# A graph network layer with a gated update on one core: V turned in the rows' PSUM bank in two halves, maxima scanned ahead of sums, and a new order of calls on VectorE, ScalarE and TensorE

## The chip, the cores and the metric

The kernel runs on one core of one Trainium2 chip. The metric is the device time in microseconds (us) of one execution of the whole program. The engines are called by the names of the profile: PE (TensorE, with PEld for its weight loads), DVE (VectorE), ACT (ScalarE), POOL (GpSimd), SP (SyncE, which only issues DMAs here).

## The reference

There are 100,000 nodes with 64 channels, and 25,000 edges sorted by the node they end in. Cut to what matters:

```python
h0 = maximum(layernorm(x), 0)
m = h0 @ weight[0]
ea = (edge_attr[:, :3] @ W_e + b_e) * ew                       # ew = edge_attr[:, 3:4]
h = concat([m[dst] * ew, m[src] * ew, ea]) @ W_pre + b_pre     # one message per edge
mean, mean_sq = segment_sum(h) / deg, segment_sum(h * h) / deg # segments: edges with the same dst
mn, mx = segment_min(h), segment_max(h)
std = sqrt(relu(mean_sq - mean * mean) + 1e-5)
agg = concat([mean, mn, mx, std])
out = concat([m, agg, agg * amp, agg * amp * att]) @ W_post + b_post
gi, gh = out @ W_ih.T + b_ih, h0 @ W_hh.T + b_hh
r, z = sigmoid(i_r + h_r), sigmoid(i_z + h_z)
n = tanh(i_n + r * h_n)
return x + (1 - z) * n + z * h0
```

A node without an edge needs only its own row. So the kernel computes every node as if it had no edge ("rows"), and the nodes that have edges once more ("edges"), and writes those results over the first ones.

## The kernel before

The work is cut into 25 blocks. A block is 4,096 rows of nodes, in four chunks of 1,024 (the last block has two chunks), and 1,024 edges, in two halves of 512 (the last has one half). One call of `step(i)` on each engine handles the rows of block i, the aggregation of the edges of block i, the gated update of the edges of block i-1 (called p, "old"), and the preparation of block i+1 (called n, "new"). Steps 1 to 23 have the same form on each engine. An engine does its calls in the order in which `step` writes them. Between engines there are only semaphores: each call waits for counts of others and raises its own.

The rows of a chunk c go this way: ACT normalizes them (`scale_rows`, eight instructions), PE transposes them into the PSUM bank TIN (`rows_in`), ACT copies TIN into HT (`take_h`), PE multiplies with the gate weights into GATE (`gates`, four matrices), ACT applies the sigmoids (`gate_r`, `gate_z`), DVE forms T and U (`reset_n`, `input_n`), ACT applies the tanh (`gate_n`), DVE forms ZH and ZN (`keep_old`, `take_new`), PE turns both back and sums them in TOUT (`rows_out`), and DVE adds x (`add_x`). When all four chunks are in OUT, SP stores them.

The edges of a block go this way: POOL gathers two rows of x for each edge (`gather`: 16 indirect DMAs, one per tile of 128 edges and per end of the edge, into one of four buffers XG). DVE takes their statistics (`edge_stats`, eight instructions, after all 16 gathers have landed), centres and scales them into V (`centre_edges`, `weights`, `weighted`). PE transposes V (`turn_v`), into the two PSUM banks EP, and ACT copies it into VTS (`take_v`). PE makes the messages in EP (`messages`), and ACT writes them and their squares to H. DVE runs a scan of sums over H and a scan of maxima over EP (`scan`, L699 and L702), the segments being marked in the tile SEG, which SP loads for each block. Then follow `means`, `variances`, `variances_up` and the root of the variances. PE projects the aggregates (`post`), DVE scales them (`post_scaled`, `post_sum`), PE turns them and makes the gates of the edges in EP (`turn_ho`, `edge_gates`), and DVE mixes the result into DG (`edge_mix_less`, `edge_mix_times`, `edge_mix_plus`).

POOL's step k is `finish(k-2)`, one TENSOR_TENSOR into RES that waits for the mix of block k-2, which is the end of DVE's step k-1; then ten gathers of block k+2, eight indirect DMAs that write RES to the output (`scatter`), and the last six gathers of block k+2. Block k+2 is looked at by `edge_stats` in DVE's step k+1.

DVE's step starts with these calls (L758), before the change:

```python
reset_n(i, 0); input_n(i, 0); add_x(p, 3); keep_old(i, 0); take_new(i, 0)
scan(i, 0); scan(i, 1); keep_h(i); reset_n(i, 1); edge_stats(n); input_n(i, 1); row_stats(n, 0)
```

Of the kernel before, what the change touches and what calls it, by code (L numbers as in the profile page):

```python
# [29 lines left out]
P = 128  # L30
# [4 lines left out]
CHUNKS = 4  # L35
# [76 lines left out]
def gnn_kernel(nc, x, gidx, keys, key_b, attr_r, by_row, by_channel, biases, b_pre, deg_hist, ident, out):  # L112
# [4 lines left out]
    with ctx:  # L117
# [193 lines left out]
        def _(sp):  # L311
# [243 lines left out]
        def _(dve):  # L555
# [130 lines left out]
            def scan(i, h, of=EP):  # L686
                if h >= halves_of(i):
# [3 lines left out]
                dve.wait_ge(q["qk_evac"], i.times(2, h + 1))  # L691
                dve.wait_ge(q["seg_loaded"], i.times(16, 16))
                wait(dve, q["sums_scanned"], i.times(2, h))
# [3 lines left out]
                s0 = 0.0 if first else S[:, before:before + 1]  # L697
                m0 = -BIG if first else MX[i.par if h else 1 - i.par][:, before:before + 1]
                dve.tensor_tensor_scan(S[:, cols], KEEP_B[:, cols], H[:, cols], s0, ALU.mult, ALU.add)\  # L699
                    .then_inc(q["sums_scanned"], 1)  # L700
# [3 lines left out]

            def means(i):

                dve.wait_ge(q["scan_done"], i.times(2, halves_of(i)))
# [50 lines left out]
            def step(i, new=True, old=True):  # L758
# [15 lines left out]
                input_n(i, 1)  # L774
                if new:
                    row_stats(n, 0)
                keep_old(i, 1)
                take_new(i, 1)
                if old:
                    post_scaled(p)  # L780
                if new:
                    row_stats(n, 1)
                if old:
                    post_sum(p)
                means(i)
                if new:
                    row_stats(n, 2)
                reset_n(i, 2)
                variances(i)
                input_n(i, 2)  # L790
                variances_up(i)
                if old:
                    edge_reset_n(p, 0)
                keep_old(i, 2)
                if old:
                    edge_input_n(p, 0)
                if new:
                    row_stats(n, 3)
                add_x(i, 0)
                if new:  # L800
                    centre_edges(n)
                    rstd(n)
                    shifts(n)
                take_new(i, 2)
                if new:
                    weights(n)
                if old:
                    edge_reset_n(p, 1)
                    edge_input_n(p, 1)
                add_x(i, 1)  # L810
                if new:
                    weighted(n)
                reset_n(i, 3)
# [754 lines left out]
```

## Time and profile before

| | us |
|---|---|
| median of 3 runs | 935.91 (935.36 to 937.05) |
| the profiled execution | 935.87 |
| its span, first to last instruction | 934.0 |
| one step in the middle of the program | 35.00 |
| busy in the span: DVE / PE / ACT / POOL | 840.4 / 805.1 / 779.0 / 659.9 |

The program has a head (block 0 and the tables, up to about 79 us), 23 steps of 35.0 us each, and a tail of about 50 us. The granted clock of TensorE is 1.00 in all the steps in the middle (the upper of its two levels). The busy time of an engine counts the duration of its instructions. Instructions of DVE that don't wait overlap a little: one of 0.68 us starts 0.60 us after the one before it. So the distance from start to start, and not the duration, tells how fast an engine goes. DMA-issuing instructions of POOL are shown with a duration, and with 0.30 us between them.

### The profile page before, as it was taken

The numbers are of one execution on the slowest core, as the hardware profiler recorded it, in microseconds if no ns is written. First come the engines' busy times: TensorE is split into PE (matmuls) and PEld (weight loads), VectorE is DVE, ScalarE is ACT, GpSimd is POOL, SyncE is SP. The second block draws the span as 40 slices with busy tenths as digits, with TensorE's granted clock in tenths as the row PEclk, the third lists the DMA queues.
The fourth block names the chain that finished last, engine by engine and source line by source line (L and its number), as shares of the span: only waits on it lengthen the run. The fifth ranks groups of instructions, "written<-read, shape, count | busy, mean of one in ns | idle before, by whom it ended". The sixth has DMA issues, their size and how long they took to land. (4 is left out here: it accounts for less than half of the span.)

```text
span 934.0 us, 13455 instructions
## 1 busy us (share of the span) xinstructions
PE 805.1 (86%) x3753; PEld 503.3 (54%) x3801; DVE 840.4 (90%) x1694; ACT 779.0 (83%) x1618; POOL 659.9 (71%) x641
## 2 busy tenths in 40 slices
PE   3838889999999999999999999999999999999970
PEld 2424565565565565565565565565565565565650
DVE  6887999999999999999999999999999999999860
ACT  3886888988988988988988988988988988989850
POOL 7787477777777777777777777777777777762144
PEclk9969999999999999999999999999999999999995
DMA  4723254254254254254354354254254354352210
GB/s 156 193 83 120 77 188 127 90 186 127 93 188 129 92 189 128 94 190 128 97 188 129 96 188 128 100 185 129 99 186 128 100 186 128 100 183 89 101 74 25
DMA packets 46220, 121.77 MB, mean 130 GB/s; under 512 B 14790, under 2 KB 17932, under 8 KB 40130
## 3 DMA queue, kind: packets, MB, share of 16 engines
q1 hardware_dynamic: 26894, 102.01, 31.8%
q0 software_dynamic: 18816, 18.07, 8.1%
q10 hardware_dynamic: 436, 0.83, 0.2%
q8 instruction: 31, 0.51, 0.2%
q14 instruction: 43, 0.35, 0.1%
HBM read 82.24 MB, written 39.86 MB: 131 GB/s over the span
## 5 line engine op out<-in xcount | busy, mean ns | idle before, releaser
L440 POOL DMA_INDIRECT XG<-in_x,GIDX x392 | 405.7, 1035 | 120.2 <-issue 112.7
L1361 PE MATMUL GATE<-HT,DW 128*128 128x512 f32 x784 | 368.5, 608 | 17.9 <-ACT HT L1061 16.1
L1061 ACT ACTIVATE XN<-X,SHIFT,RSTD 128x64 f32<-128x64 f32 x784 | 270.2, 434 | 4.7 <-DVE SHIFT L618 4.1
L455 POOL DMA_INDIRECT out<-RES,FIRST_SIDX x196 | 211.3, 1078 | 73.0 <-issue 58.3
L1361 PEld LDWEIGHTS GATE<-HT,DW 128*128 128x128 f32 x784 | 138.7, 192 | 174.6 <-issue 97.3
L1061 ACT ACTIVATE NN<-U,DB 128x512 f32<-128x512 f32 x98 | 71.1, 726 | 66.8 <-DVE U L656 66.6
L1424 PE MATMUL EP<-SW,HOT 128*128 128x256 f32 x384 | 98.5, 379 | 1.2
L606 DVE BATCH_NORM_STATS2 STATS<-X 128x6 f32<-128x128 f32 x392 | 85.9, 285 | 6.4 <-DMA X<-in_x 6.4
L1370 PE MATMUL TOUT<-ID,ZH 128*128 128x128 f32 x392 | 60.6, 277 | 29.3 <-DVE OUT L683 29.3
L647 DVE SCALAR_TENSOR_TENSOR T<-GATE,DB,SR 128x512 f32<-128x512 f32 x98 | 73.1, 746 | 12.7 <-ACT SR L1061 11.4
L1370 PEld LDWEIGHTS TOUT<-ID,ZH 128*128 128x128 f32 x392 | 45.3, 141 | 71.5 <-issue 66.7
L1424 PEld LDWEIGHTS EP<-SW,HOT 128*128 128x128 f32 x384 | 73.2, 191 | 13.4 <-issue 0.3
L450 POOL TENSOR_TENSOR RES<-DG,XG 128x512 f32<-128x512 f32 (+1 forms) x25 | 31.1, 1246 | 69.6 <-DVE DG L756 69.6
L1061 ACT ACT_TABLE_LOAD x57 | 73.1, 1283 | 4.0 <-issue 3.1
L656 DVE TENSOR_TENSOR U<-T,GATE 128x512 f32<-128x512 f32 x98 | 67.2, 685 | 9.0 <-DVE T L647 1.0
L1401 PE MATMUL EP<-ROWP,MST 128*128 128x128 f32 x384 | 74.8, 276 | 0.0
L1402 PE MATMUL EP<-ROWP,MX 128*128 128x128 f32 x384 | 74.2, 275 | 0.0
L1061 ACT ACTIVATE GATE<-GATE,DB 128x512 f32<-128x512 f32 x98 | 63.6, 649 | 6.0 <-PE GATE L1361 5.4
L672 DVE SCALAR_TENSOR_TENSOR ZN<-GATE,NN 128x512 f32<-128x512 f32 x98 | 67.0, 684 | 1.4 <-ACT NN L1061 1.4
L699 DVE TENSOR_TENSOR_SCAN S<-SEG,S,H 128x512 f32<-128x512 f32 x48 | 61.1, 1272 | 7.5 <-ACT H L1061 7.3
L1061 ACT ACTIVATE SR<-GATE,DB 128x512 f32<-128x512 f32 x98 | 66.8, 681 | 1.2 <-PE GATE L1361 0.9
L665 DVE TENSOR_TENSOR ZH<-HT,GATE 128x512 f32<-128x512 f32 x98 | 66.5, 678 | 0.3 <-ACT GATE L1061 0.3
(193 smaller groups left out, 1350.9 us busy)
## 6 DMA issues: line engine op xcount, KB each, us to landing
SEG<-seg_rows SPq DMA_DIRECT2D x25, 1536.0 KB
out<-OUT SPq DMA_DIRECT2D x24, 1024.0 KB, 5.0
X<-in_x SPq DMA_DIRECT2D x23, 1024.0 KB
parked<-RES SPq DMA_DIRECT2D x25, 256.0 KB
XG<-in_x,GIDX POOLq DMA_INDIRECT x392
out<-RES,FIRST_SIDX POOLq DMA_INDIRECT x196
ATT<-attr_rows SPq DMA_DIRECT2D x75, 30.0 KB
X<-in_x SPq DMA_DIRECT2D x3, 512.0 KB, 8.1
```

Source lines behind the costliest of these rows:

```text
L440: pool.indirect_dma_start(XG[b.slot][:, t, w, :], None, x, bass.IndirectOffsetOnAxis(GIDX[:, at:at + 1], 0)).then_inc(gathered[b.slot], 16)
L455: pool.indirect_dma_start(out, bass.IndirectOffsetOnAxis(index[:, at + t:at + t + 1], 0), results[:, t, :], None, bounds_check=bound, oob_ ...
L606: last = dve.bn_stats(STATS[:, k, :, :].rearrange("p w k -> p (w k)"), X[b.par][:, 2 * k:2 * k + 2, :].rearrange("p g c -> p c g"))
L647: making("t", stt(T[:, :], GATE[:, 2, :], DB[:, 2:3], SR[c % 2][:, :], ALU.add, ALU.mult))
L656: tt(U[c % 2][:, :], T[:, :], GATE[:, 3, :], ALU.add).then_inc(q["t_u"], 1)
L672: stt(ZN[c % 2][:, :], GATE[:, 1, :], 1.0, NN[c % 2][:, :], ALU.subtract, ALU.mult, reverse0=True)\
L1061: return act.activation(out_, in_, func, **kw)
L1361: mm(GATE[:, g, :], DW[:, g, :], HT[c % 2][:, :], start=True, stop=True).then_inc(q["gates_done"], 1)
L1370: last = mm(TOUT[:, P * k:P * k + P], part[c % 2][:, P * k:P * k + P], ID[:, :], is_transpose=True, start=part is ZH and k == 0, stop=part ...
L1401: mm(to[:, t, :], sums_of(b)[:, cols], OW1[:, 0:P], start=True, stop=False)
L1402: last = mm(to[:, t, :], MX[b.par][:, cols], OW2[:, 0:P], start=False, stop=True)
L1424: last = mm(to[:, t, :], HOT[:, cols], SW[:, :], start=False, stop=t % 2 == 1, skip_group_check=True)
```

## The change

There is no new computation. The parts are these.

1. `turn_v` and `take_v` are cut into halves. PE now turns V into the bank TIN, which the rows use too, one half (four transposes) at a time. A half must be copied out by ACT before the next half, or the next chunk of rows, is written to TIN (`turned_copied`). The wait for EP (`gru_u`) moves from `turn_v` to `messages`.
2. `scan` is cut into `scan_max` and `scan_sum`, which are called apart. Waits that stood for "both scans are done" are adjusted: `means` and ACT's `messages` wait for the sums, `post` waits for `qk_evac` and the maxima, and SP's `load_segments` waits for the maxima and the means.
3. The calls of `step` get a new order on DVE, ACT and PE.

```diff
             def load_segments(b):
...
+                wait(sp, q["scan_done"], b.times(2))
                 wait(sp, q["means_ready"], b.times(1))
...
+            def scan_sum(i, h):
+                if h >= halves_of(i):
+                    return
+
+                cols = slice(HALF * h, HALF * h + HALF)
+                first = h == 0 and i.j is None and i.off == 0
+                before = EB - 1 if h == 0 else HALF - 1
+                s0 = 0.0 if first else S[:, before:before + 1]
+                dve.wait_ge(q["seg_loaded"], i.times(16, 16))
+                dve.wait_ge(q["qk_evac"], i.times(2, h + 1))
+                wait(dve, q["sums_scanned"], i.times(2, h))
+                dve.tensor_tensor_scan(S[:, cols], KEEP_B[:, cols], H[:, cols], s0, ALU.mult, ALU.add)\
+                    .then_inc(q["sums_scanned"], 1)
+
             def means(i):
 
-                dve.wait_ge(q["scan_done"], i.times(2, halves_of(i)))
+                dve.wait_ge(q["sums_scanned"], i.times(2, halves_of(i)))
...
                 keep_old(i, 0)
-                take_new(i, 0)
-                scan(i, 0)
-                scan(i, 1)
-                keep_h(i)
-                reset_n(i, 1)
                 if new:
                     edge_stats(n)
+                take_new(i, 0)
+                scan_sum(i, 0)
+                scan_max(i, 0)
+                reset_n(i, 1)
+                scan_max(i, 1)
                 input_n(i, 1)
+                scan_sum(i, 1)
+                keep_h(i)
...
-            def take_v(i):
-                halves_out(i, VTS, q["vt_done"], q["qk_done"], q["vt_copied"], halves_of(i))
+            def take_v(i, h):
+                if h >= halves_of(i):
+                    return
+                act.wait_ge(q["vt_done"], i.times(2, h + 1))
+                wait(act, q["qk_done"], i.times(2))
+                act_on(VTS[:, HALF * h:HALF * h + HALF], TIN[:, :], ACT.Copy).then_inc(q["vt_copied"], 1)
...
+            def turned_copied():
+                if rows_turned[0]:
+                    pe.wait_ge(q["td_copied"], rows_turned[0])
+                if halves_turned[0]:
+                    pe.wait_ge(q["vt_copied"], halves_turned[0])
...
-            def turn_v(i):
+            def turn_v(i, h):
+                if h >= halves_of(i):
+                    return
                 pe.wait_ge(q["norm_done"], i.times(1, 1))
-                wait(pe, q["gru_u"], i.next(-2).times(2, 2))
-                tiles_turned(V, q["vt_done"], tiles_of(i))
+                turned_copied()
+                halves_turned[0] += 1
+                for t in range(TH):
+                    last = tr(TIN[:, P * t:P * t + P], V[:, TH * h + t, :], ID[:, :])
+                last.then_inc(q["vt_done"], 1)
...
-                pe.wait_ge(q["vt_copied"], i.times(2, halves_of(i)))
+                wait(pe, q["gru_u"], i.next(-2).times(2, 2))
+                pe.wait_ge(q["vt_copied"], i.times(2, h + 1))
```

What stands in a row on DVE at the start of a step in the middle, before (T and U are those of `reset_n` and `input_n`, S and MX the two scans, HO `keep_h`, XG0 the gathered rows of the next block):

```order
L656 TENSOR_TENSOR U0<-T,GATE 128x512
L683 TENSOR_TENSOR OUT<-X0,TOUT 128x512
L665 TENSOR_TENSOR ZH0<-HT0,GATE 128x512
L672 SCALAR_TENSOR_TENSOR ZN0<-GATE,NN0 128x512
L699 SCALAR_TENSOR_TENSOR S<-SEG,S,H 128x512
L702 SCALAR_TENSOR_TENSOR MX1<-SEG,MX0,EP 128x512
L699 SCALAR_TENSOR_TENSOR S<-SEG,S,H 128x512
L702 SCALAR_TENSOR_TENSOR MX1<-SEG,MX1,EP 128x512
L637 SCALAR_TENSOR_TENSOR HO1<-EC,RSTD 128x8x64
L647 SCALAR_TENSOR_TENSOR T<-GATE,DB,SR1 128x512
L585 BN_STATS STATS<-XG0 128x6 x8
L656 TENSOR_TENSOR U1<-T,GATE 128x512
```

And after the change, at the same place of DVE's program:

```order
L657 TENSOR_TENSOR U0<-T,GATE 128x512
L684 TENSOR_TENSOR OUT<-X0,TOUT 128x512
L666 TENSOR_TENSOR ZH0<-HT0,GATE 128x512
L586 BN_STATS STATS<-XG0 128x6 x8
L673 SCALAR_TENSOR_TENSOR ZN0<-GATE,NN0 128x512
L713 SCALAR_TENSOR_TENSOR S<-SEG,S,H 128x512
L699 SCALAR_TENSOR_TENSOR MX1<-SEG,MX0,EP 128x512
L648 SCALAR_TENSOR_TENSOR T<-GATE,DB,SR1 128x512
L699 SCALAR_TENSOR_TENSOR MX1<-SEG,MX1,EP 128x512
L657 TENSOR_TENSOR U1<-T,GATE 128x512
L713 SCALAR_TENSOR_TENSOR S<-SEG,S,H 128x512
L638 SCALAR_TENSOR_TENSOR HO1<-EC,RSTD 128x8x64
```

The statistics of the next block's gathered rows (BN_STATS) moved from behind the scans and T to the fourth place, and T and U of chunk 1 now stand between the scans.

PE at the end of a step and the start of the next, before (TIN the bank of the rows, V the edges, TOUT the rows turned back):

```order
L1350 MATMUL TIN<-ID,XN1 128x128 x4
L1376 MATMUL EP<-ID,V 128x128 x8
L1361 MATMUL GATE<-HT0,DW 128x512 x4
L1370 MATMUL TOUT<-ID,ZH1 128x128 x4
L1370 MATMUL TOUT<-ID,ZN1 128x128 x4
L1392 MATMUL EP<-VTS,QW 128x512
```

And after, at the same place of PE's program:

```order
L1381 MATMUL TIN<-ID,XN1 128x128 x4
L1401 MATMUL TOUT<-ID,ZH0 128x128 x4
L1401 MATMUL TOUT<-ID,ZN0 128x128 x4
L1418 MATMUL TIN<-ID,V 128x128 x4
L1392 MATMUL GATE<-HT0,DW 128x512 x2
L1418 MATMUL TIN<-ID,V 128x128 x4
L1392 MATMUL GATE<-HT0,DW 128x512 x2
L1401 MATMUL TOUT<-ID,ZH1 128x128 x4
L1401 MATMUL TOUT<-ID,ZN1 128x128 x4
L1429 MATMUL EP<-VTS,QW 128x512
```

The eight transposes of V became two groups of four in the bank TIN, each behind a copy by ACT, with two of the four gate products between them.

The rest of DVE's new order, by its calls: `keep_old(1)`, `take_new(1)`, `row_stats(0)`, `post_scaled`, `means`, `post_sum`, `reset_n(2)`, `row_stats(1)`, `variances`, `input_n(2)`, `variances_up`, `row_stats(2)`, `row_stats(3)`, `add_x(0)`, `keep_old(2)`, `take_new(2)`, `edge_reset_n(0)`, `rstd`, `edge_input_n(0)`, `shifts`, `centre_edges`, `weights`, `weighted`, `add_x(1)`, `reset_n(3)`, `input_n(3)`, `edge_reset_n(1)`, `keep_old(3)`, `edge_input_n(1)`, `add_x(2)`, `edge_mix_less`, `take_new(3)`, `edge_mix_times`, `edge_mix_plus`. POOL's order is unchanged.

## Rows read from the trace of the kernel before

**Rows 1.** Windows: one step in the middle; busy us and count by engine.

```profile
core 0: us, PE busy (x) PEld busy (x) DVE busy (x) ACT busy (x) POOL busy (x), PEclk, DMA share, GB/s
499.47:534.47 35.00, 32.30 (x154) 20.20 (x155) 33.34 (x67) 31.14 (x67) 26.52 (x25) 1.00 0.43 137
```

**Rows 2.** Timeline, DVE, that step: start, duration, engine, line, operation, idle before.

```profile
502.22 1.28 DVE L699 TENSOR_TENSOR_SCAN S<-SEG,S,H 128x512 f32<-128x512 f32 x1 [0.27 <-ACT H L1061]
...
504.59 1.26 DVE L699 TENSOR_TENSOR_SCAN S<-SEG,S,H 128x512 f32<-128x512 f32 x1
...
506.94 0.69 DVE L637 SCALAR_TENSOR_TENSOR HO<-EC,RSTD 128x512 f32<-128x512 f32 x1
508.00 0.75 DVE L647 SCALAR_TENSOR_TENSOR T<-GATE,DB,SR 128x512 f32<-128x512 f32 x1 [0.37 <-ACT SR L1061]
508.67 1.66 DVE L585 BATCH_NORM_STATS2 STATS<-XG 128x6 f32<-128x128 f32 x8
510.23 0.68 DVE L656 TENSOR_TENSOR U<-T,GATE 128x512 f32<-128x512 f32 x1
...
514.78 1.22 DVE L711 TENSOR_TENSOR MST<-S,SEG 128x1024 f32<-128x1024 f32 x1
...
517.88 1.22 DVE L716 TENSOR_TENSOR MST<-MST,M 64x1024 f32<-64x1024 f32 x1 [0.42 <-ACT M L1061]
519.13 0.69 DVE L656 TENSOR_TENSOR U<-T,GATE 128x512 f32<-128x512 f32 x1
519.85 0.69 DVE L721 TENSOR_SCALAR MST<-MST 64x1024 f32<-64x1024 f32 x1
...
527.24 1.22 DVE L631 SCALAR_TENSOR_TENSOR V<-EC,RW 128x1024 f32<-128x1024 f32 x1
528.38 0.74 DVE L647 SCALAR_TENSOR_TENSOR T<-GATE,DB,SR 128x512 f32<-128x512 f32 x1
529.26 0.69 DVE L656 TENSOR_TENSOR U<-T,GATE 128x512 f32<-128x512 f32 x1
...
530.46 0.69 DVE L745 TENSOR_TENSOR DG<-HO,NG 128x512 f32<-128x512 f32 x1
```

**Rows 3.** Timeline, POOL: a row of the head, then that step.

```profile
112.33 1.27 POOL L450 TENSOR_TENSOR RES<-DG,XG 128x512 f32<-128x512 f32 x1 [11.79 <-DVE DG L756]
...
498.16 1.26 POOL L450 TENSOR_TENSOR RES<-DG,XG 128x512 f32<-128x512 f32 x1 [1.20 <-DVE DG L756]
499.69 0.96 POOL L440 DMA_INDIRECT XG<-in_x,GIDX  x1 [0.27 <-POOL RES L450]
...
502.21 0.94 POOL L440 DMA_INDIRECT XG<-in_x,GIDX  x1 [0.30 <-issue]
...
504.70 1.90 POOL L440 DMA_INDIRECT XG<-in_x,GIDX  x1 [0.30 <-issue]
...
518.46 1.50 POOL L455 DMA_INDIRECT out<-RES,FIRST_SIDX  x1 [0.30 <-issue]
520.26 1.13 POOL L455 DMA_INDIRECT out<-RES,FIRST_SIDX  x1 [0.30 <-issue]
...
528.13 1.15 POOL L440 DMA_INDIRECT XG<-in_x,GIDX  x1 [0.30 <-issue]
...
530.83 1.13 POOL L440 DMA_INDIRECT XG<-in_x,GIDX  x1 [0.30 <-issue]
533.16 1.26 POOL L450 TENSOR_TENSOR RES<-DG,XG 128x512 f32<-128x512 f32 x1 [1.20 <-DVE DG L756]
```

**Rows 4.** Timeline, all engines, at the second sums scan of an earlier step.

```profile
294.57 0.94 POOL L440 DMA_INDIRECT XG<-in_x,GIDX  x1 [0.30 <-issue]
294.60 1.26 DVE L699 TENSOR_TENSOR_SCAN S<-SEG,S,H 128x512 f32<-128x512 f32 x1
```

**Rows 5.** DMA queue of POOL in the window 532.5:533.2: packets, MB, share.

```profile
q0 software_dynamic: 32, 0.03, 21.8%
```

**Rows 6.** Timeline, ACT, that step, around its longest wait.

```profile
510.95 0.72 ACT L1061 ACTIVATE NN<-U,DB 128x512 f32<-128x512 f32 x1 [2.50 <-DVE U L656]
```

More of the change, by code:

```diff
@@ L684, in add_x, with scan_max @@
                    TOUT[:, :], ALU.add).then_inc(q["out_done"], 1)
-            def scan(i, h, of=EP):
+            def scan_max(i, h, of=EP):
                 if h >= halves_of(i):
@@ L791, in step @@
                 variances_up(i)
+                if new:
+                    row_stats(n, 2)
+                    row_stats(n, 3)
+                add_x(i, 0)
+                keep_old(i, 2)
+                take_new(i, 2)
                 if old:
                     edge_reset_n(p, 0)
-                keep_old(i, 2)
+                if new:
+                    rstd(n)
                 if old:
@@ L998, in _ @@
             take_new(b0, 3)
-            scan(b0, 0)
+            scan_max(b0, 0)
+            scan_max(b0, 1)
             rstd(b1)
             shifts(b1)
-            scan(b0, 1)
+            scan_sum(b0, 0)
+            scan_sum(b0, 1)
             means(b0)
@@ L1029, in last_step @@
                 post_sum(p)
-                scan(i, 0, TOUT)
+                scan_max(i, 0, TOUT)
+                scan_sum(i, 0)
                 means(i)
@@ L1162, in messages @@
                 act.wait_ge(q["qk_done"], i.times(2, h + 1))
-                wait(act, q["scan_done"], i.next(-1).times(2, h + 1))
+                wait(act, q["sums_scanned"], i.next(-1).times(2, h + 1))
                 cols = slice(HALF * h, HALF * h + HALF)
@@ L1259, in _ @@
             gate_n(b0, 2)
-            take_v(b0)
+            take_v(b0, 0)
+            take_v(b0, 1)
             gate_r(b0, 3)
@@ L1346, in rows_in @@
                 pe.wait_ge(q["xn_scaled"], i.times(CHUNKS, c + 1))
-                wait(pe, q["td_copied"], i.times(CHUNKS, c))
+                turned_copied()
+                rows_turned[0] += 1
                 for k in range(4):
@@ L1396, in post @@
                 pe.wait_ge(q["std_ready"], b.times(1, 1))
-                if scans is not None:
+                if scans is None:
+                    pe.wait_ge(q["scan_done"], b.times(2, halves_of(b)))
+                else:
+                    pe.wait_ge(q["qk_evac"], scans.times(2, halves_of(scans)))
                     pe.wait_ge(q["scan_done"], scans.times(2, halves_of(scans)))
@@ L1441, in step @@
                     edge_gates(p, 0)
-                rows_out(i, 0)
                 gates(i, 3, (0, 2))
+                rows_out(i, 1)
+                gates(i, 3, (3, 1))
                 if old:
                     edge_gates(p, 1)
-                rows_out(i, 1)
-                gates(i, 3, (3, 1))
+                if new:
+                    rows_in(n, 0)
                 rows_out(i, 2)
                 if new:
-                    rows_in(n, 0)
-                    turn_v(n)
+                    turn_v(n, 0)
                     gates(n, 0, (0, 2))
+                    turn_v(n, 1)
                     gates(n, 0, (3, 1))
@@ L1470, in _ @@
             gates(b0, 3)
-            turn_v(b0)
+            turn_v(b0, 0)
+            turn_v(b0, 1)
             rows_out(b0, 2)
@@ L1487, in last_step @@
             def last_step(i, p):
-                pe.wait_ge(q["vt_copied"], i.times(2, halves_of(i)))
+                pe.wait_ge(q["gru_u"], i.next(-2).times(2, 2))
                 post(p, None)
@@ L1496, in last_step @@
                 edge_gates(p, 0)
+                pe.wait_ge(q["qk_evac"], i.times(2, 1))
                 pe.wait_ge(q["scan_done"], i.times(2, 1))
```

80 lines of the change are left out of this document (37 added, 43 removed).

## The prediction

> **What bounds the kernel now.** I looked at one step in the middle first, because 23 steps of 35.0 us make 805 of the 935.9 us. The window of one step [rows 1] shows DVE busy for 33.34 of 35.00 us, PE for 32.30, ACT for 31.14. So DVE sets the pace. Second, DVE's timeline in that step [rows 2]: it sits idle three times, 0.27 us for H, 0.37 for SR, 0.42 for the squares of the means, all three from ACT. Third, POOL. The window calls it busy for 26.52 us, which looks like slack, but its timeline [rows 3] shows one wait for another engine in the whole step: 1.20 us for DG, ahead of RES. The other gaps are the 0.30 us between two indirect DMAs. From RES at 498.16 to the end of that row of work at 533.16 - 1.20 = 531.96 are **33.80 us**. So POOL is the second bound, 1.2 us behind DVE.
>
> What the reader is to see in [rows 3] are the long DMA issues. One takes 0.94 to 0.97 us as a rule, but 1.90, 1.50, 1.13, 1.15 and 1.13 here. Beside them in [rows 2] stands each time a DVE instruction with two inputs in SBUF, and the issue ends 0.86 us after that one ends: L716 ends at 519.10, the issue at 519.96; L721 at 520.54 and 521.39; V at 528.46 and 529.28; DG at 531.15 and 531.96. The issue at 504.70 began 0.11 us after the scan of S (504.59) and ended 2.01 us after the scan's start. But the issue at 502.21, 0.01 us ahead of the other scan of S (502.22), took 0.94, and so did one 0.03 us ahead of a scan [rows 4]. So whichever of the two starts first goes on, and a DMA issue that starts during such a DVE instruction is held to its end. The instructions of this kind are the two scans of S, HO of `keep_h`, MST, L716, L721, EC, V and the three of DG, some 11 us in a step. T, U, ZH, ZN, the scans of MX and `add_x` read PSUM and don't hold POOL.
>
> The Trainium skill (SBUF — State Buffer, Who interferes with whom) describes a port pair that DVE and GpSimd share as an exclusive lock, but says that a tensor_tensor takes only its read side, while descriptor generation is taken (inferred there) to need the write side, so that only the tensor_scalar would hold it up. L716 and DG are tensor_tensor, and the trace shows both holding POOL (0.86 us, as above): here the measurement decides.
>
> **The change, part by part.** DVE has the same instructions, in other places. The three idle times (1.06 us) go if ACT keeps up, and with each some 0.09 us of lost overlap (T at 508.00 lasts 0.75, yet BN starts 0.67 later) [rows 2]. Of dependent neighbours, T and U stay together twice (0.88 us from start to start, against 0.67), the drain around L716 and L721 stays (L716 to U 1.25 us), and UG no longer follows TG directly (about 0.1 us). Sum: 1.06 + 0.27 + 0.1 = 1.4, so DVE alone would need **33.6 us** for a step.
>
> V through TIN: the copies and transposes are as many as before. PE and ACT have 2.7 and 3.9 us of idle time in a step [rows 1]. I followed the three lists of calls through a step of 33.6 us with these distances; ACT's long wait for U (2.50 us) [rows 6] shrinks to under 1 us, and the tightest places are `add_x(p, 3)` (late by about 0.1 us) and `post_scaled` (just in time). So this part costs 0 to 0.2 us, hidden by the idle time of PE and ACT; without that cover it is a rival, below. Maxima earlier, SP's added wait: the segments are loaded after `means` anyway, so 0.
>
> **`edge_stats(n)` moves ahead.** This is where a new wait comes. Today it starts 6.45 us behind the first scan of S (508.67 and 502.22) [rows 2]; in the new order it ends one instruction ahead of that scan, so it starts 2.16 us ahead of it (1.56 for itself, 0.60 for ZN). The gathers that it needs are the last things in POOL's step before. The last issue starts at 530.83 and ends at 531.96 [rows 3], and its packets (32, all of them) moved between 532.5 and 533.2 [rows 5], so it lands **1.25 us** after its issue, at 533.2. Today `edge_stats` comes at 508.67 + 35.00 = 543.67: 10.5 us of cover. In the new order it would come at 502.22 + 33.6 - 2.16 = 533.7, with 0.5 us of cover, and less, as the addition into DG that lets POOL begin its step (RES) now stands last in DVE's step, behind which T starts at once. If POOL's step is longer than DVE's, POOL works without a pause from then on and DVE waits for it, here.
>
> How long is POOL's step in the new order? Without stalls it is 1.53 (RES to the first gather [rows 3]) + 16 x 1.245 (502.21 to 504.70 is two of them) + 8 x 1.285 = 31.7 us; 33.8 - 31.7 = 2.1 us are stalls now. Now I lay POOL's row against DVE's, with 0 at the start of `edge_stats`. DVE, by the distances of [rows 2] (`edge_stats` 1.56, an instruction of 512 columns 0.60, a scan 1.18, T 0.67): first S at 2.16, second S at 6.95 to 6.99, HO 8.1, MST 11.3, L716 14.6 to 15.8, L721 16.6 to 17.3, EC 21.9 to 23.1, V 23.2 to 24.4, DG 28.3, 29.5 and 30.2 to 30.9. POOL: last gather issued at -1.25, RES, gathers at 0.28, 1.55, 2.80. The third starts inside S and ends at 2.16 + 2.01 = 4.17. Then 4.48, 5.73, **6.97**. If that sixth gather starts ahead of the second S, it ends at 7.9. The next is held by HO to 9.6, then 9.9, 11.2, 12.4 (held to 13.4 by MST's end); writes at 13.7, 15.0 (held by L716 to 16.7), 17.0 (by L721 to 18.1), 18.4, 19.7, 21.0, 22.3 (by EC to 24.0), 24.3 (by V to 25.3); gathers at 25.6, 26.8, 28.1, 29.35, 30.6 (by the last DG to 31.75), 32.05, ending at 33.0. Plus 1.25 to land: the next `edge_stats` starts at **34.25**. That is POOL's step, more than DVE's 33.6, and it covers the small waits of DVE above.
>
> The sum against the profiled execution of 935.87 us, which is the median within 0.04: the first three steps go at DVE's pace, since POOL is ahead after the head (its first RES waits 11.79 us for DG [rows 3]), 3 x 1.4 = 4.2 us. Twenty steps at 34.25: 20 x 0.75 = 15.0 us. In the head V's halves cost up to 1.3 us, but POOL's gathers of block 2 are late there too, and `edge_stats` now waits for them, so I take 0, with 1.5 either way; the tail has the same chain of POOL, 0 within 1. 935.9 - 19.2 = **916.7 us**.
>
> **The rivals.**
>
> (a) The sixth gather starts behind the second S. It is at 6.97, the scan at 6.95 to 6.99: the trace can't tell. It holds 0.01 and 0.03 us ahead as free, 0.11 us behind as held [rows 2 to 4]. If it is held to 8.1, everything behind it comes one DMA issue (1.25 us) later, and the step is **35.5 us**: longer than now. Then 935.9 - 4.2 + 20 x 0.5 = **941.7 us**, slower. From an order that lets DVE start S first by a few hundredths of a us, this decides. For it: POOL's stalls would be 3.8 us against 2.1 now. Against: in two of three close meetings POOL was ahead and free.
>
> (b) POOL doesn't bind: gathers land early enough, the stalls fall well, or DVE's instructions with two SBUF inputs don't hold it as I read. Then DVE's 33.6 us is the step: 935.9 - 23 x 1.4 = **903.7 us**, rounded 904. Against: it would need POOL's stalls to stay at 1.9 us in a denser DVE step. By the rule of the Trainium skill's page named above, only L721 would hold POOL, POOL's step would be about 31.9 us, and the time this same 904.
>
> (c) PE and ACT don't keep up: rows and V share TIN, a copy lies between each two groups of transposes, and PE's `rows_in(1)` and `gates(1)` wait for ACT. If DVE loses another 0.6 us beyond POOL's cover, half of what it waits for ACT today, the step is 34.8 and the time 935.9 - 4.2 - 20 x 0.2 = **927.7 us**. For it: the two tight places. Against: the idle times of [rows 1].
>
> (d) The change doesn't do what it says, and all sits at 35.0: I see no way, since DVE's waits at the scans are parted from their sources; it has the share near no change.
>
> **How the numbers follow.** Forecast 0.45; (a) 0.24; (b) 0.13; (c) 0.15; near no change 0.03. Faster by over 0.2% (1.9 us, about what a measurement of this kernel can tell from no change) is forecast, (b) and nearly all of (c): 0.72. Slower is (a) and a remainder: 0.25. The range must reach from (b) to (a), as leaving out (a) alone would leave out more than 0.2: 904 to 942. The likeliest case by itself spans 34.1 to 34.4 us a step, 912 to 921.
>
> **What would show it.** In the profile after: the period of the steps (34.25, 35.5 or 33.6); DVE idle ahead of L586, the `edge_stats`, for 0.5 us or more with a gather or DMA as releaser, and POOL without its wait for DG ahead of RES; a long gather issue at the first S; at the second S the sixth gather ahead of it (forecast) or 1.99 us long (a). If DVE waits for ACT or PE instead, it is (c). If POOL keeps a wait for DG, (b). The prediction is wrong if the stalls fall otherwise, since each that comes or goes moves the step by up to 1.25 us.

## The result, and the profile after

| | us | against before |
|---|---|---|
| before, run beside it | 936.48 median (935.36 to 938.26) | |
| after | **957.07** median (955.80 to 959.23) | 1.022, 95% interval 1.0192 to 1.0249: slower; whether by over 2%, the interval leaves open |
| after, the profiled execution | 959.23, its span 957.5 | |

The forecast was 916.7 us, its range 904 to 942. The time lies above both. The page of the changed kernel, its share of busy time and, from its list of the costliest groups, the one of `edge_stats`:

```profile
PE 808.7 (84%) x3801; PEld 517.1 (54%) x3801; DVE 834.1 (87%) x1694; ACT 781.1 (82%) x1618; POOL 692.2 (72%) x641
...
L586 DVE BATCH_NORM_STATS2 STATS<-XG 128x6 f32<-128x128 f32 x196 | 40.7, 280 | 54.3 <-DMA XG<-in_x,GIDX 54.3
```

DVE has 6 us less of busy time than before (840.4), so its instructions overlap a little better. But it now stands idle for 54.3 us in front of `edge_stats` alone. That wait is larger than the whole loss of 20.6 us. The span less the wait, 957.5 - 54.3 = 903.2 us, is only an estimate of what is left without it; the experiments below measure that. POOL's busy time rose from 659.9 to 692.2 us with the same instructions, so it was held more. The waits of the changed kernel, those of these two engines (what is waited for, us in total, times, longest):

```profile
POOL RES L451 <- DVE DG L767: 61.8, 10, 14.4
DVE STATS L586 <- DMA XG<-in_x,GIDX: 54.3, 14, 7.6
```

Before, POOL waited for DG once in every step [rows 3]. Now it does so ten times in the whole run, and in the other steps it has no pause at all. DVE's timeline shows how the 54.3 us are spread; here are the `edge_stats` of several steps, a last DG, a first scan of S and two second ones (start, duration, and in brackets the idle time ahead and its releaser):

```profile
185.57 1.67 DVE L586 BATCH_NORM_STATS2 STATS<-XG 128x6 f32<-128x128 f32 x8 [0.62 <-DMA XG<-in_x,GIDX]
...
192.52 1.28 DVE L713 TENSOR_TENSOR_SCAN S<-SEG,S,H 128x512 f32<-128x512 f32 x1
...
215.70 0.69 DVE L767 TENSOR_TENSOR DG<-DG,NG 128x512 f32<-128x512 f32 x1
...
226.84 1.66 DVE L586 BATCH_NORM_STATS2 STATS<-XG 128x6 f32<-128x128 f32 x8 [7.59 <-DMA XG<-in_x,GIDX]
...
515.06 1.66 DVE L586 BATCH_NORM_STATS2 STATS<-XG 128x6 f32<-128x128 f32 x8
...
517.22 1.27 DVE L713 TENSOR_TENSOR_SCAN S<-SEG,S,H 128x512 f32<-128x512 f32 x1
...
521.99 1.28 DVE L713 TENSOR_TENSOR_SCAN S<-SEG,S,H 128x512 f32<-128x512 f32 x1
...
549.27 1.66 DVE L586 BATCH_NORM_STATS2 STATS<-XG 128x6 f32<-128x128 f32 x8 [0.24 <-DMA XG<-in_x,GIDX]
```

Of the 14 waits seven are short (5.3 us together), one stands in the head (6.38), and six are long, one in every third or fourth step: five of 7.5 us and one of 5.00, 42.6 us together. The steps that don't wait are short, 549.27 - 515.06 = 34.2 us. The timeline of POOL, for the same two places (the gathers are L441):

```profile
184.02 1.28 POOL L451 TENSOR_TENSOR RES<-DG,XG 128x512 f32<-128x512 f32 x1
...
192.57 1.98 POOL L441 DMA_INDIRECT XG<-in_x,GIDX  x1 [0.30 <-issue]
...
218.77 0.94 POOL L441 DMA_INDIRECT XG<-in_x,GIDX  x1 [0.30 <-issue]
219.74 1.27 POOL L451 TENSOR_TENSOR RES<-DG,XG 128x512 f32<-128x512 f32 x1
...
258.13 1.27 POOL L451 TENSOR_TENSOR RES<-DG,XG 128x512 f32<-128x512 f32 x1 [3.55 <-DVE DG L767]
...
515.18 0.94 POOL L441 DMA_INDIRECT XG<-in_x,GIDX  x1 [0.31 <-issue]
516.43 0.94 POOL L441 DMA_INDIRECT XG<-in_x,GIDX  x1 [0.30 <-issue]
517.68 1.57 POOL L441 DMA_INDIRECT XG<-in_x,GIDX  x1 [0.30 <-issue]
519.55 0.94 POOL L441 DMA_INDIRECT XG<-in_x,GIDX  x1 [0.30 <-issue]
520.80 0.94 POOL L441 DMA_INDIRECT XG<-in_x,GIDX  x1 [0.30 <-issue]
522.04 1.97 POOL L441 DMA_INDIRECT XG<-in_x,GIDX  x1 [0.30 <-issue]
```

The gather that meets the second scan of S starts 0.05 us behind it (522.04 and 521.99; 192.57 and 192.52) and lasts 1.97 and 1.98 us. In each of the 21 steps from 124 to 849 us this gather starts 0.05 to 0.20 us behind the scan and lasts 1.83 to 2.05 us. POOL's step without a pause is 219.74 - 184.02 = 35.72 us, against 33.7 for DVE (measured below). So POOL falls behind. From the end of DVE's last DG to the start of RES it is 0.84 us, then 2.10, then 3.35 in three steps in a row (the last is 219.74 - 215.70 - 0.69). At 3.35 the last gather of a step, 218.77, comes behind something else, which the timeline of the DMA issues of SP shows:

```profile
218.67 0.34 SPq L378 DMA_DIRECT2D out<-OUT  x1
219.06 0.43 SPq L353 DMA_DIRECT2D X<-in_x  x1
```

These are the store of the rows and the load of the next ones, 1 MB each. The DMA queues by windows of one us (q0 is POOL's, q1 is SP's; packets, MB, share) tell what becomes of the gather. In the window 220 to 221, and in each up to 225, the queue of POOL has no packet:

```profile
q1 hardware_dynamic: 48, 0.39, 98.8%
```

And in the window 225 to 226:

```profile
q1 hardware_dynamic: 91, 0.35, 88.8%
q0 software_dynamic: 32, 0.04, 11.2%
```

The windows behind that have 65 and 69 packets of q0, the backlog. `edge_stats` starts at 226.84, **7.1 us** after the issue ended at 219.71, where [rows 5] had 1.25. While it waits, POOL goes on and gets ahead again; the next RES waits 3.55 us for DG, and the lag starts anew. The windows of the step before the long wait and of the step with it, busy us and counts by engine:

```profile
184.00:219.00 35.00, 32.61 (x158) 20.81 (x157) 33.78 (x68) 31.74 (x66) 27.70 (x25) 1.00 0.42 134
219.00:254.00 35.00, 27.79 (x127) 18.41 (x125) 27.07 (x57) 24.58 (x51) 27.69 (x26) 0.90 0.42 136
```

PE, DVE and ACT lose 5 to 7 us each in the second, POOL nothing. PE's granted clock falls to 0.90, that is, the lower of the two levels for a part of it.

### The profile page after: what moved, and what is told of

Read it like the earlier page. It is cut to its first block and busy times, and to the rows that moved or that the text cites. A ratio compares the mean times of both kernels' runs of the same rounds, so it can differ in the third digit from the quotient of the medians.

```text
span 957.5 us, 13604 instructions
## 1 busy us (share of the span) xinstructions
PE 808.7 (84%) x3801; PEld 517.1 (54%) x3801; DVE 834.1 (87%) x1694; ACT 781.1 (82%) x1618; POOL 692.2 (72%) x641
## 5 line engine op out<-in xcount | busy, mean ns | idle before, releaser
L441 POOL DMA_INDIRECT XG<-in_x,GIDX x392 | 419.4, 1070 | 120.4 <-issue 110.5
L1392 PE MATMUL GATE<-HT,DW 128*128 128x512 f32 x784 | 373.3, 608 | 47.1 <-DVE ZN L673 31.4
L456 POOL DMA_INDIRECT out<-RES,FIRST_SIDX x196 | 230.4, 1176 | 71.7 <-issue 58.6
L1392 PEld LDWEIGHTS GATE<-HT,DW 128*128 128x128 f32 x784 | 141.0, 193 | 190.3 <-issue 110.4
L607 DVE BATCH_NORM_STATS2 STATS<-X 128x6 f32<-128x128 f32 x392 | 83.3, 279 | 6.2 <-DMA X<-in_x 5.5
L586 DVE BATCH_NORM_STATS2 STATS<-XG 128x6 f32<-128x128 f32 x196 | 40.7, 280 | 54.3 <-DMA XG<-in_x,GIDX 54.3
L1401 PEld LDWEIGHTS TOUT<-ID,ZH 128*128 128x128 f32 x392 | 48.5, 146 | 72.2 <-issue 71.9
L1381 PE MATMUL TIN<-ID,XN 128*128 128x128 f32 x392 | 62.9, 285 | 19.9 <-ACT XN L1076 19.9
L1381 PEld LDWEIGHTS TIN<-ID,XN 128*128 128x128 f32 x392 | 46.3, 144 | 43.9 <-ACT XN L1076 33.0
```

Of the source, the lines that this page charges most:

```text
L441: pool.indirect_dma_start(XG[b.slot][:, t, w, :], None, x, bass.IndirectOffsetOnAxis(GIDX[:, at:at + 1], 0)).then_inc(gathered[b.slot], 16)
L456: pool.indirect_dma_start(out, bass.IndirectOffsetOnAxis(index[:, at + t:at + t + 1], 0), results[:, t, :], None, bounds_check=bound, oob_ ...
L607: last = dve.bn_stats(STATS[:, k, :, :].rearrange("p w k -> p (w k)"), X[b.par][:, 2 * k:2 * k + 2, :].rearrange("p g c -> p c g"))
L1381: last = tr(TIN[:, P * k:P * k + P], XN[i.par][:, g:g + 2, :].rearrange("p g c -> p (g c)"), ID[:, :])
L1392: mm(GATE[:, g, :], DW[:, g, :], HT[c % 2][:, :], start=True, stop=True).then_inc(q["gates_done"], 1)
L1401: last = mm(TOUT[:, P * k:P * k + P], part[c % 2][:, P * k:P * k + P], ID[:, :], is_transpose=True, start=part is ZH and k == 0, stop=part ...
```

## The experiments

The theory after this reading had two causes in a row. First, POOL's step is too long because a gather is held behind the second scan of S. Second, once POOL lags, its last gather goes into the queues behind 2 MB of SP's and lands 7 us late. The rivals: that PE or ACT don't keep up with the new order and the DMA wait is only where it shows; that the statistics ahead are bad by themselves; that V in TIN is the loss. Each experiment was timed against the kernel before, on the same chip; its median was 936.0 beside the first four, 936.4 beside the others.

### Half of the gathers

```diff
-                    for w in range(2):
+                    for w in range(2 if b.off < 4 else 1):
...
```

> The changed kernel with 8 gathers a block in place of 16 from block 4 on: the second row of each edge (the one of its source) is left out and keeps what an earlier block put there, so the output is not the reference's; all else has the same instructions. Theory (POOL's row of DMA issues sets the step, through the gathers that edge_stats waits for): POOL's step loses 8 x 1.25 = 10 us, edge_stats no longer waits, and DVE's own pace remains, 33.6 us a step: 902 to 906 us. Rival (PE and ACT don't keep up with V in the rows' bank): nothing changes on them, so the time stays above 945 us.

909.54 us (909.15 to 910.22), ratio 0.9724 (0.9708 to 0.974). The step is 33.71 us. The waits of POOL:

```profile
POOL RES L451 <- DVE DG L767: 231.2, 24, 14.4
```

POOL now waits in every step, and DVE waits for no gather in the middle. Apart from the count that `edge_stats` waits for, lowered to match, nothing was changed on PE, ACT or DVE, so those engines do keep up at 33.71, and the 47.5 us come from the gathers. The time lies 3.5 us above the expected range; DVE's own step of 33.7 in place of 33.6 makes 2.5 us of that, and the rest was not taken apart.

### SP's store waits for the gathers

```diff
                 sp.wait_ge(q["out_done"], i.times(CHUNKS, chunks_of(i)))
+                if i.off + 2 < BLOCKS:
+                    g = i.next(2)
+                    sp.wait_ge(gathered[g.slot], g.turn(16 * 2 * TILES) - 16 * 2 * (TILES - tiles_of(g)))
```

> The changed kernel; SP waits for the 16 gathers of block k+2 before it issues the 1 MB store of OUT (and the 1 MB load of X behind it) of step k. Theory (some gathers are issued behind the store and the load and then land 7 us late instead of 1.2): the waits of 7.6 us ahead of edge_stats go, what remains is POOL's step without a pause, 35.7 us: 948 to 952 us, with the waits ahead of edge_stats all alike and under 3 us. Rival (the landing has nothing to do with the store and the load): the long waits stay and the time is 957 us or more.

947.93 us (942.49 to 949.4), ratio 1.0117 (1.008 to 1.0154), 9.1 us less than after. Its waits, and the last gather of a step with the `edge_stats` that waits for it, from the timeline:

```profile
DVE STATS L589 <- DMA XG<-in_x,GIDX: 33.4, 20, 2.2
```

```profile
219.98 0.95 POOL L444 DMA_INDIRECT XG<-in_x,GIDX  x1 [0.30 <-issue]
220.95 1.27 POOL L454 TENSOR_TENSOR RES<-DG,XG 128x512 f32<-128x512 f32 x1
222.41 0.69 DVE L589 BATCH_NORM_STATS2 STATS<-XG 128x6 f32<-128x128 f32 x3 [1.97 <-DMA XG<-in_x,GIDX]
222.47 0.35 SPq L381 DMA_DIRECT2D out<-OUT  x1
```

With the store behind the gather (222.47), the gather lands 222.41 - 220.93 = 1.48 us after its issue, and no wait is over 2.2 us. This shows the second cause: what made it 7 us was the order of the two in the queues. But DVE now waits some 2 us in nearly every step, and POOL's lag stays at 3.35 or less. The steps are 35.6 to 36.1 us, POOL's own. The collision is the smaller part of the loss, and the held gather the larger. (SP's wait moves the store and the load together, so which of the two keeps the gather back stays open.)

### The statistics back behind `take_new(i, 1)`

```diff
                 keep_old(i, 0)
-                if new:
-                    edge_stats(n)
                 take_new(i, 0)
...
                 if new:
+                    edge_stats(n)
                     row_stats(n, 0)
```

> The changed kernel with one call moved back: edge_stats(n) stands behind take_new(i, 1), about 9 us later in the step than in the change. Theory: the gathers have 9 us more to land; POOL, whose step is 35.7 us against DVE's 33.6, falls behind by some 2 us a step until this cover is used up, after 4 to 6 steps, and only then DVE waits: 920 to 940 us. Rival (moving edge_stats ahead is the whole loss, POOL's row of issues is none): 902 to 906 us. Rival (PE and ACT): 945 us or more.

921.97 us (919.67 to 922.25), ratio 0.9847 (0.9828 to 0.9865). No gather is waited for, and the lag is 0.85 in nearly every step. The step is 34.37 us, since DVE has new waits:

```profile
DVE S L713 <- ACT H L1075: 10.1, 20, 1.2
DVE T L648 <- PE GATE L1391: 6.4, 23, 1.2
```

In the changed order the statistics, 1.57 us, stood ahead of both. They had covered what DVE waits for here. So the place that made the DMA wait has a worth of its own, some 12 us.

### All 16 gathers ahead of the writes

```diff
-            FIRST = 5
+            FIRST = 8
```

> The changed kernel with one number changed on POOL: all 16 gathers of block k+2 are issued ahead of the 8 writes of block k-2, in place of 10 ahead and 6 behind. POOL's row of work is as long as before. Theory: the last gather is issued some 10 us earlier in POOL's step, so DVE waits only when POOL has fallen behind by 12 us or more, after 6 or more steps: 910 to 930 us. Rival (only POOL's throughput counts, and 24 issues a step are 24 issues): 945 to 957 us.

940.44 us (938.77 to 943.32), ratio 1.0058 (1.0038 to 1.0077). The expectation missed by 10 us. The waits:

```profile
DVE STATS L586 <- DMA XG<-in_x,GIDX: 33.4, 9, 7.5
```

The last gather is now early, so several steps pass without a wait, but POOL's whole step is still longer than DVE's (35 to 37 us). The lag grows to 14.4 us over some eight steps, until it reaches the gathers all the same. Cover for the last gather doesn't help an engine whose total is too long; it only puts the wait off.

### One instruction between: ZH of chunk 1 ahead of the second scan of S

```diff
                 input_n(i, 1)
+                keep_old(i, 1)
                 scan_sum(i, 1)
                 keep_h(i)
-                keep_old(i, 1)
```

This was run first together with SP's wait from above:

> e2 with one call of DVE moved: keep_old(i, 1) (ZH, which reads PSUM) stands ahead of scan_sum(i, 1) in place of behind keep_h, so the second scan of S starts 0.6 us later. Theory (a DMA issue of POOL is held by a DVE instruction with two SBUF inputs only if it starts behind it): the gather that now starts 0.05 us behind the second S and is held 1.0 us starts ahead of it; the held time of the gathers behind changes too, and POOL's step without a pause goes from 35.65 to 34.3 us, as laid out in the prediction's walk: 918 to 928 us. Rival (the order of two starts does not matter, the load of both is the same): POOL's step stays within 0.2 us and the time at 945 to 950 us.

912.12 us (910.4 to 913.05), ratio 0.9731 (0.9708 to 0.9754), 6 us below the expected range, as the step is 33.7 us and not the 34.3 taken from the prediction's walk. Then alone:

> Kernel after with one call moved: ZH of chunk 1 stands ahead of the second scan of sums instead of behind HO. It shifts the second scan by 0.6 us against POOL's gathers, and nothing else. Theory (the sixth gather of a step is held by the second scan of S, POOL's step is 35.7 for that reason, POOL lags until its last gather falls behind SP's store and load and lands 7 us late): that gather starts ahead of the scan, POOL's step falls to 33.7 to 34.3 us, the lag doesn't grow past 1.5 us, no wait for a gather over 1 us is left, and the time is 905 to 918 us. Rival (the collision with the store and load has a cause of its own and the hold at the second scan only adds to it): waits of 6 to 8 us stay, some of them, and the time is over 930 us. Rival two (DVE's order is at fault and not POOL): within 3 us of 957.

**908.90 us** (907.98 to 909.2), ratio 0.9695 (0.9677 to 0.9713). One call of 0.6 us, moved by two places, takes 48 us off the changed kernel. The timelines of DVE and of POOL around the second scan:

```profile
495.15 0.67 DVE L666 TENSOR_TENSOR ZH<-HT,GATE 128x512 f32<-128x512 f32 x1
495.75 1.27 DVE L713 TENSOR_TENSOR_SCAN S<-SEG,S,H 128x512 f32<-128x512 f32 x1
496.95 0.66 DVE L638 SCALAR_TENSOR_TENSOR HO<-EC,RSTD 128x512 f32<-128x512 f32 x1
```

```profile
495.35 0.94 POOL L441 DMA_INDIRECT XG<-in_x,GIDX  x1 [0.30 <-issue]
496.60 1.18 POOL L441 DMA_INDIRECT XG<-in_x,GIDX  x1 [0.30 <-issue]
```

The gather of 495.35 is 0.40 us ahead of the scan and lasts 0.94; the next is held by 0.24 and not by 1.03. POOL's step is 33.7 us, its lag is never over 0.85 in the middle, and no `edge_stats` in the middle waits. The time is as low as with half of the gathers, so POOL no longer costs anything. With SP's wait in addition the time is 3.2 us higher: without a lag there is no collision, and the wait only holds the store and the load back.

### HO ahead instead, the statistics back

To the kernel with the statistics back, this was added:

```diff
                 keep_old(i, 0)
+                keep_h(i)
                 take_new(i, 0)
...
                 scan_sum(i, 1)
-                keep_h(i)
```

> e3 (edge_stats moved back) with keep_h(i) moved from behind the second sums scan to ahead of take_new(i, 0), where DVE in e3 waits 0.23 us for H and 0.23 us for a gate product. Theory: these waits are filled, DVE's pace goes from 34.37 to about 33.8 us; POOL's step (34.4 us or more) then is the longer one, and POOL falls behind within its cover of 9 us: 908 to 918 us. Rival (POOL already sets the 34.37 us of e3): the time stays at 920 to 924 us.

908.96 us (908.18 to 909.63), ratio 0.9704 (0.9683 to 0.9724), steps of 33.77 us. It gets to the same time in another way: HO, 0.6 us, gives ACT the time for H, and the wait of 10.1 us for it is gone. POOL's lag grows to 4.60 us in the second half of the run, and no statistics wait for it. Then both together, HO ahead, the statistics back and ZH ahead:

> The experiment with the statistics behind ZN of chunk 1 and HO ahead of ZN of chunk 0, and with ZH of chunk 1 ahead of the second scan of sums as well. That experiment took 908.96 us at DVE's own pace of 33.7 us. Theory (POOL no longer binds there, so taking another hold from it gives nothing): 906 to 910 us, steps of 33.6 to 33.8 us. Rival (POOL's remaining lag of up to 4.6 us still costs something): 903 to 906 us.

921.74 us (919.28 to 924.03), ratio 0.9835 (0.9807 to 0.9864). Theory and rival of this run both missed by more than 10 us. The waits point to the reason:

```profile
DVE ZH L666 <- ACT GATE L1075: 10.0, 24, 0.5
...
DVE T L648 <- PE GATE L1391: 5.3, 19, 1.2
```

With the statistics behind, DVE reaches T and ZH of chunk 1 earlier, and ZH now waits for ACT's sigmoid in every step, 0.4 us. From the last DG to that T it is 7.16 us here (490.31 to 497.47, with a wait in it) and 7.82 in the kernel with ZH ahead and the statistics ahead (518.81 to 526.63). Behind the scan ZH had 1.2 us of cover. So the two cures don't add up. That moving ZH ahead is free only while the statistics stand ahead of it is the reading of these waits.

### V turned in EP, as before

To the kernel with ZH ahead, this was added:

```diff
...
-                turned_copied()
-                halves_turned[0] += 1
+                wait(pe, q["gru_u"], i.next(-2).times(2, 2))
                 for t in range(TH):
-                    last = tr(TIN[:, P * t:P * t + P], V[:, TH * h + t, :], ID[:, :])
+                    last = tr(EPT[:, TH * h + t, :], V[:, TH * h + t, :], ID[:, :])
...
```

ACT's `take_v` copies from EP to match. V is still turned in halves.

> The experiment with ZH of chunk 1 ahead of the second scan of sums, with part 1 of the change undone in its place: V is turned in EP, as in the kernel before, in halves, and PE waits for the last U of the edges before it does so. Read against that experiment, run beside it, it prices V in TIN. Theory (V in TIN takes the transposes off the wait for U of the edges, and in the new order V is turned later than U of chunk 1 of the edges allows only by a little): 3 to 20 us slower than the experiment beside it. Rival (the place of V is worth nothing, the order of the calls is all): within 1.5 us of it. Rival two (V in TIN is a loss, as it shares the bank with the rows and waits for ACT's copies): faster than it by 2 us or more.

925.42 us (924.69 to 926.4), ratio 0.9872 (0.9854 to 0.989): 16.5 us slower than with V in TIN. The steps are 34.38 us. The wait of PE, and the one of DVE that follows from it:

```profile
PE EP L1417 <- DVE UG L751: 16.9, 23, 1.1
```

```profile
DVE OUT L684 <- PE TOUT L1401: 15.6, 22, 0.9
```

So turning V in TIN pays 0.7 us in a step, once the gathers are out of the way: PE would otherwise stand still for UG with its transposes for `add_x` behind it.

### The old order with the statistics ahead

```diff
                 keep_old(i, 0)
+                if new:
+                    edge_stats(n)
                 take_new(i, 0)
...
                 reset_n(i, 1)
-                if new:
-                    edge_stats(n)
                 input_n(i, 1)
```

This is the kernel before with this one part of the change.

> The kernel before with one part of the change alone: edge_stats(n) stands behind keep_old(i, 0) in place of behind reset_n(i, 1). Theory: DVE's wait for H goes (-0.3 us a step), but POOL's row against DVE's is a new one, the gathers are needed 8 us earlier, and any step of POOL over some 36 us runs into the store and the load; with POOL's step between 33.8 and 35.7 us the time is 930 to 950 us, with waits for gathers ahead of edge_stats in some steps. Rival (early statistics do no harm where the rest of the order is the old one): no such waits, 928 to 934 us.

950.16 us (948.69 to 950.67), ratio 1.0141 (1.0118 to 1.0164). The time is at the upper end of what was expected, the cause is not the expected one. In the steps POOL lags by 0.08 us only, it waits for DG in each, and no `edge_stats` waits, except once in the head, for 6.6 us. The step is 35.41 us, and this is the wait that grew, from 10.5 us in the kernel before:

```profile
DVE MST L716 <- ACT M L1061: 33.5, 23, 2.2
```

Against its 23 us more stand 7.4 us less of waiting for SR and 6.4 less for H, which leaves the 0.41 us of a step. The remaining 4 us are lost in the head: the first RES comes at 116.58 us and not at 112.33. ACT's M comes late behind its turned HO and its NN, which wait for PE and DVE by 1.8 us each (0.78 and 2.50 before). Why the wait for PE grew is not shown; that the statistics behind the scans had covered it is argued from the order. This kernel loses 13.7 us and the changed one 20.6. In the steps the two losses have different causes, which a time alone would not have told.

### What holds POOL

At the end of the kernel before, where POOL writes the last rows, DVE gets nine more instructions, into a tile that is no longer read:

```diff
                 edge_mix_plus(i, LAST_TILES)
+                for k in range(3):
+                    link(tt(M2[:, :], H[:, :], VTS[:, :], ALU.add))
+                for k in range(3):
+                    link(tt(M2[:, :], H[:, :], EP[:, :], ALU.add))
+                for k in range(3):
+                    link(ts(M2[:, :], H[:, :], 1.0, None, ALU.mult))
```

> The kernel before, with nine instructions of DVE added at its end, where DVE is idle and POOL issues its last twelve writes: three tensor_tensor of 128x1024 with both inputs in SBUF, three of the same size with one input in PSUM, three tensor_scalar in SBUF. Nobody reads their results. Theory: a write that POOL starts during one of the first three lasts until 0.86 us behind its end, up to 2.0 us in place of 0.97; the three with PSUM leave it at 0.97; the tensor_scalar hold it like the first. Rival (only the tensor_scalar takes the side of the port that descriptors need): the first three leave it at 0.97 as well.

938.8 us in a single execution. POOL and DVE in the timeline (L1056 reads H and VTS, both SBUF; L1058 reads EP in PSUM; L1060 has one input):

```profile
914.18 3.73 DVE L1056 TENSOR_TENSOR M<-H,VTS 128x1024 f32<-128x1024 f32 x3
914.55 1.69 POOL L455 DMA_INDIRECT out<-RES,FIRST_SIDX  x1 [0.30 <-issue]
...
917.95 3.73 DVE L1058 TENSOR_TENSOR M<-H,EP 128x1024 f32<-128x1024 f32 x3
919.10 0.97 POOL L455 DMA_INDIRECT out<-RES,FIRST_SIDX  x1 [0.30 <-issue]
920.38 0.97 POOL L455 DMA_INDIRECT out<-RES,FIRST_SIDX  x1 [0.30 <-issue]
...
921.72 2.40 DVE L1060 TENSOR_SCALAR M<-H 128x1024 f32<-128x1024 f32 x3
...
922.38 1.15 POOL L455 DMA_INDIRECT out<-RES,FIRST_SIDX  x1 [0.28 <-POOL RES L450]
```

An issue that starts during a TENSOR_TENSOR with two SBUF inputs lasts 1.69 us. Its end, 916.24, is 0.84 us behind the end of the instruction it met (914.18 + 1.22 = 915.40, with the duration of one such instruction). With one input in PSUM it lasts 0.97, as alone. During the TENSOR_SCALAR it lasts 1.15, and a second one, started at 923.84, lasts 1.13 and ends 0.85 us behind the last TENSOR_SCALAR. This is the rule with which the prediction worked, and it holds for a TENSOR_SCALAR with one SBUF input too. The rule of the Trainium skill (SBUF — State Buffer, Who interferes with whom), by which descriptor generation isn't held by a tensor_tensor (marked there as inferred), doesn't hold here: 1.69 against 0.97.

### The old kernel with half of the gathers

```diff
-                    for w in range(2):
+                    for w in range(2 if b.off < 4 else 1):
...
```

> Kernel before with half of the gathers left out: of the two rows per edge only the first is gathered from block 4 on, the statistics wait for as many, and the second row is what a buffer held earlier. Theory (before, DVE sets the pace, POOL was 1.2 us behind it, its stalls cost nothing): 933 to 936 us, no gain, while the same edit on the kernel after took 47.5 us off. Rival (POOL already held the kernel before back, for instance by RES and DG or by its part of the port): 915 to 928 us.

936.91 us (935.29 to 940.2), ratio 1.0008 (0.9994 to 1.0021), no gain, and 0.9 us above the expected range. The wait of POOL grows, from 69.6 us:

```profile
POOL RES L450 <- DVE DG L756: 285.1, 24, 16.3
```

The step stays at 35.00. So before the change POOL was no bound, though only 1.2 us away from being one. The same edit is worth nothing there and 47.5 us in the changed kernel: the change moved the bound from DVE to POOL.

## Why the prediction was wrong

- **What bounds the kernel before: right.** DVE with 1.2 us of room on POOL; half the gathers changed nothing.
- **DVE's own step of 33.6 us: right within 0.1.** 33.71 with half of the gathers and with ZH ahead. Those 0.1 us are 2.5 us of the run.
- **V in TIN costs next to nothing, PE and ACT keep up: right,** and it was undervalued: without it the new order loses 16.5 us. Rival (c) didn't come. (That value was measured in the order with ZH ahead.)
- **`edge_stats` ahead makes DVE wait for the gathers: right** in kind, 54.3 us, though in few long waits and not in an even one in each step. Its other side, that the statistics cover H and the gates of chunk 1 (12 us when they go back), the prediction had not seen.
- **What holds an issue, and by how much: right** (1.69 and 0.97), with one wrong reading: L721 is a TENSOR_SCALAR with one input (`MST<-MST`), not an instruction with two. It holds an issue all the same (1.13 and 1.15).
- **First failed step: the likeliest branch at the second scan.** The walk put the gather at 6.97 and the scan at 6.95 to 6.99. Counted from the `edge_stats` at 515.06 they came at 6.98 and 6.93. The walk was exact to some hundredths, and yet the forecast took the side "ahead" with 0.45, on two close meetings of three. Those told what follows when POOL is first, not who would be first here. The runs show the other side, in every step. That is rival (a): its step of 35.5 us was measured as 35.6 to 35.7. (Its gather was written as held to 8.1, the end of the scan; it is held to 8.95, 2.03 us behind the scan's start, and the price of one issue came out all the same.) The kernel in which SP waits is that rival without anything else: 947.9 us, where 941.7 was worked out. The difference is 6.2 us, of which 5.4 are 20 steps of 0.27 us more (35.77 on the mean); the rest was not taken apart. The price of the branch "ahead", a step of 34.25 us, no run shows in this order of calls. In the nearest kernel, ZH ahead, POOL has no pause either and keeps to DVE's 33.71 us, and the time of 908.9 us lies 7.8 below the forecast of 916.7.
- **Second failed step: "Plus 1.25 to land".** This term was taken as a constant, from one row in a step where nothing else moved. Once POOL lags by 3.35 us, its last issue (218.77) falls behind SP's store (218.67), and the term is 7.1 us. This made the 9.1 us between 947.9 and 957.1. The range ended at 942, the worked-out price of rival (a), with nothing for such a meeting. The question "what else stands in the queues when this transfer comes later" wasn't asked of SP's issues, and the kernel before could have answered it. There SP issues the store at 500.78 and the load at 501.17. POOL issues four gathers from 500.96 to 506.60, 128 packets, but its queue moves only 46 from 502 to 508, none of them in the first two us, and 125 in the two us after. Nothing waited for those gathers, so it cost nothing.
- **The reading of the tie.** An outcome that turns on 0.05 us of DVE's order isn't a matter of chance from step to step here. The meeting comes out the same each time (192.57 behind 192.52, 522.04 behind 521.99), though the lags differ. The rows show what ties the two: the gather of 517.68 is held by the first scan of S until 519.25, 2.03 us behind that scan's start, and the one of 188.10 is held as far behind the scan of 187.75, though it began 0.35 and not 0.46 us behind it. From there POOL's next gathers come at fixed distances, the third at 4.82 us behind the first scan, and DVE's second scan comes at 4.77. In the earlier step the two distances are the same. Both were in the walk (4.81 and 4.79 to 4.83), so the tie was one between two fixed distances, closer than the walk knew them.

## What to carry to other kernels

When one engine's instruction can hold another's, lay the two rows against each other with start times before moving anything, and leave some tenths of a us at each meeting; one cheap instruction (ZH, 0.6 us) put between turned 957 us into 909. Treat the landing time of a transfer as a function of what is in the queues at that moment: find which large transfer stands next to it, and how much later it may be issued before the two change places. And when an engine's total in a step is too long, cover for its last result only puts the wait off.

## What was not expected of the hardware

- A gather of POOL issued 0.1 us behind a store of 1 MB of SP, itself followed by a load of 1 MB, had no packet moved for five us, while SP's queue moved 34 to 48 packets in each us. The Trainium skill (DMA: Bandwidth & Descriptors, Queues, rings and completion order) says that an engine takes turns between its queues packet by packet. The trace shows no such turns in these windows: 0 packets of q0 from 220 to 225, against 32 in the us before and 32, 65 and 69 in the three after. Whether POOL's packets stood ready in its queue all that time, and why it stood still, no run here tells; that the order of the two issues decides, the kernel with SP's wait shows (1.48 us and 7.1 us).
- A meeting 0.05 us behind the start of a scan held an issue for the whole of it (1.97 us), and one 0.01 us ahead of it, in the kernel with SP's wait and ZH ahead (494.06 and 494.07), lasted 0.94. At the scans of S the border is that sharp. At other instructions it isn't clean to some hundredths: in the kernel with HO and ZH ahead an issue at 264.94, 0.01 us ahead of MST, lasted 2.04, and in the changed kernel one at 291.32, 0.03 us behind the start of a DG, lasted 0.94.
- The long waits cost PE its clock: the granted clock was 1.00 in the step from 184 to 219 and 0.90 in the one from 219 to 254. There PE stood idle for DVE for 5.39 us, up to 229.14. The clock was still 1.00 from 224 to 226, 0.85 from 226 to 228, and 0.50, the lower of the two levels, from 228 to 234, though PE was at work again for nearly five of these six us; from 234 to 238 it was 0.97.
